# Shared experts of the first MoE layer computed over pairs of tiles with the weights stationary, and one pair of four moved to the start of the kernel

## The chip, the cores and the metric

The kernel runs on one NeuronCore of one Trainium2 chip. The metric is the device time of one execution in microseconds (us). TensorE is called PE, VectorE DVE, ScalarE ACT, GpSimd POOL, and SP is the engine whose queue issues most of the DMAs. Each engine runs its own instruction list in order and waits on semaphores.

## The reference, cut to what matters

Two layers, each an attention and a mixture of experts, over 1024 tokens (4 sequences of 256) of width 256. The change touches only the experts of layer 0:

```python
def _swiglu(t, wa, wb, wo):
    h = silu(t @ wa.T) * (t @ wb.T)
    return h @ wo.T

scores = softmax(t @ gate_w.T)               # 16 experts
weights, indices = top_k(scores, 2)
for e in range(16):                          # routed experts, INTER = 176
    y += _swiglu(t, w1[e], w3[e], w2[e]) * w_e[:, None]
z = _swiglu(t, sw1, sw3, sw2)                # shared experts, 2 x 176 = 352 wide
return y + z
```

Here `t` is the layer's input normalised per token. Everything is in float32.

## The kernel before, in words

The tokens are 8 tiles of 128. Layer 0's attention (`attns[0]`) runs over 4 batches of 2 tiles, along a list of beats written out by hand (`SCHEDULE`). A step such as `project`, `turn`, `max` or `settle` is put on a beat, and every engine walks the same list and does its part of each step. The first 17 beats fill the pipeline: normalisation of the input tiles (`settle`, on DVE, with a power on POOL), their transposes into `xnT` (`x`), the three projections of batch 0 (`project`, L799), the rotary step on DVE (`turn`, L1411), the split into parts on ACT and POOL (`high`, `rest`), and the DMA round trip (`stage`, `load`). Row maxima (`max`, L1464 and L1471) start at beat 17. Weights of the experts are loaded from beat 30 on, one DMA every second beat (`bulk`).

The normalised tokens are then scattered by expert into 31 slot tiles in DRAM. `experts0` runs rounds n = 0 to 52. In a round PE does `up(n)` (L998, 128 tokens stationary, 352 weight columns moving), `turn_hidden(n - 1)` (L1013, two transposes of the hidden values) and `down(n - 2)` (L1021). ACT does a Silu (L1186) and copies the transposed values, DVE multiplies the two halves (L1774) and evacuates the result of `down` (L1784). Rounds 0 to 30 are the routed slot tiles. Rounds 31 to 46 are the shared experts: 8 tiles times 2 experts, in the same form, with `xnT` as stationary operand, and DVE evacuates the first expert's result (L1788) and adds the second's (L1791).

When all routed results are stored, POOL fetches them back with 16 indirect DMAs (L1302), two for each tile. `combine(t)` on DVE (L1743) adds the two weighted routed rows to the shared result of tile t, ACT applies a Silu, `one(t)` on DVE (L1732) forms the layer's residual and its statistics, and for each pair of tiles a power on POOL, `rescale` and `normalize` (L1369) give the next layer's input. `back_at` puts `combine(t)` at rounds 38, 39, 40, 41, 43, 45, 47 and 49, `one(t)` two rounds and the normalisation three rounds later. From round 45 on the first steps of layer 1's attention (`attns[1].early`) are mixed into the rounds: transposes, projections and turns of batches 0 and 1. On DVE a round is: early steps, `combine`, `one`, `normalize`, then the multiplication and the evacuation. When the rounds end, `attns[1].steps` goes on with row maxima, router and the rest of layer 1.

Of the kernel before, what the change touches and what calls it, by code (L numbers as in the profile page):

```python
# [23 lines left out]
P = 128  # L24
ALU = mybir.AluOpType
# [25 lines left out]

TOKENS = BATCH * SEQ
# [12 lines left out]
         bulk=(30, 2),  # L65
# [20 lines left out]
         + [("up", e, 1) for e in range(EXPERTS0)] + [("down", e, 2) for e in range(0, EXPERTS0, 2)])  # L86
# [114 lines left out]
def program(nc, x_d, consts_d, rope_d, wqkv0_d, wo0_d, lam_d, gn_d, gate0_d, w13_d, w2_d,  # L201
            wqkv1_d, bqk_d, bv_d, wo1_d, bo_d, gate1_d, f1a_d, f1b_d, out_d, x0_slots_d, y0_slots_d, x1_slots_d, y1_slots_d,
            k0_parts_d, q0_parts_d, parts1_d):
    with ExitStack() as ctx:
# [79 lines left out]
        y_back = moe.piece([TILES, TOP, D])  # L284

# [16 lines left out]
        def qk_piece(words, groups):  # L302
# [31 lines left out]
        hidT = work.piece([2, 2, P])  # L334
        x_again = work.piece([TILES, D])
        acc = work.piece([TILES, D])
        gval = work.piece([TILES, D])
# [3 lines left out]
        ld = {n: sem("ld_" + n) for n in ("tables", "cst", "ident", "wqkv", "wqkv_rest", "rope", "wo", "gate", "lam", "gn", "bias", "w13", "w2",  # L341
                                          "x2", "wqkv1", "wo1", "f1")}
# [3 lines left out]
        zeroed = sem("zeroed")  # L346
# [7 lines left out]
        dve_c, act_c, pool_c = sem("dve_chain"), sem("act_chain"), sem("pool_chain")  # L354
# [31 lines left out]
        def attention_state(n, maps, kgroups, vheads, vwidth, kof):  # L386
# [105 lines left out]
            for kind, w in steps:  # L492
# [18 lines left out]
                elif kind == "out":  # L511
                    a.pj.plan_both(("o", w), "act" if n == 0 else "dve")
                elif kind == "max":
# [7 lines left out]
            return a  # L521

# [78 lines left out]
        m0.dn = Ring(banks[6:8], sem("m0_dn_full"), dve=sem("m0_dn_free"))  # L601
# [3 lines left out]
        for n in range(N0):  # L605
            if n < SLOT_TILES0:
                m0.xt.plan_both(n, "act")
            m0.up.plan_both(n, "dve")
            m0.ht.plan_both(n, "act")
            m0.dn.plan_both(n, "dve")  # L610
# [19 lines left out]
        def _(sp):  # L630
# [16 lines left out]
            sp.dma_start(gate[:, :, :], gate0_d).then_inc(ld["gate"], 16)  # L647
            sp.dma_start(gate1[:, :, :], gate1_d).then_inc(ld["gate"], 16)
            sp.dma_start(lamv[:, :, :], lam_d.partition_broadcast(P)).then_inc(ld["lam"], 16)
            sp.dma_start(gn[:, :, :], gn_d).then_inc(ld["gn"], 16)  # L650
            sp.dma_start(tables, consts_d[:, C_TABLES:]).then_inc(ld["tables"], 16)
            def bulk(kind, at, n):
# [4 lines left out]
                elif kind == "up":  # L657
                    sp.dma_start(w13[:, at:at + n], w13_d[:, at:at + n]).then_inc(ld["w13"], 16)
                elif kind == "down":
                    sp.dma_start(w2[0:FH, at:at + n], w2_d[:, at:at + n]).then_inc(ld["w2"], 16)  # L660
                else:
                    sp.wait_ge(zeroed, 1)
# [70 lines left out]
            for n in range(SLOT_TILES0 + 5):  # L733
# [4 lines left out]
                if n == 3:  # L738
                    sp.dma_start(x_again, x_d.rearrange("(t p) d -> p t d", p=P)).then_inc(ld["x2"], 16)
                if n >= 5:  # L740
# [9 lines left out]
            sp.dma_start(wo[:, 0:2, :], wo1_d).then_inc(ld["wo1"], 16)  # L750
# [1116 lines left out]
```

## Time and profile before

| what | us |
|---|---|
| median of 3 runs | 543.9 (542.84 to 544.36) |
| profiled execution, its own time | 546.77 |
| span of its trace | 545.0 |
| PE busy | 440.9 (81%) |
| DVE busy | 325.9 (60%) |
| ACT busy | 188.7 (35%) |
| POOL busy | 184.8 (34%) |

The span runs from the first to the last instruction of the profiled execution; its own time is the device time of the same execution, 1.8 us more. The shares are means over stages with different limits, so the stages are read one by one.

### The profile page before, as it was taken

To read this page: it belongs to the slowest core of one execution; us is meant where nothing else is said; L and a number is where in the kernel's file an instruction comes from. 1 tells how busy PE (TensorE), PEld (TensorE's weight loads), DVE (VectorE), ACT (ScalarE), POOL (GpSimd) and SP (SyncE) were. 2 spreads that over 40 slices of the span, in tenths; PEclk is the share of its full clock that TensorE was granted. 3 is DMA by queue.
4 is the path that set the end of the run, shared out by engine and by line. 5 is a ranking of instruction groups with operands and counts; after the bars stand their busy time and mean duration, and the time that the engine had idled before them with its cause. 6 is when DMAs were issued, how large, how long until landed. Compare 5 with 4: busy or idle time off the path is not lost.

```text
span 545.0 us, 10275 instructions
## 1 busy us (share of the span) xinstructions
PE 440.9 (81%) x3600; PEld 305.3 (56%) x3600; DVE 325.9 (60%) x831; ACT 188.7 (35%) x407; POOL 184.8 (34%) x224
## 2 busy tenths in 40 slices
PE   3456898878898998799999999765594969889960
PEld 2324666544574564477776776553573646577640
DVE  3786647799887765135331338788569566732335
ACT  1101324443444555633453323121103333454212
POOL 2333200353786214004000047243606385411324
PEclk9857979999999999999999999889567989899985
DMA  7340775466496520413332253033623747000114
GB/s 230 95 122 2 232 225 164 139 200 200 124 292 192 158 55 3 135 60 98 108 106 70 77 188 102 10 92 112 176 86 100 220 150 229 27 2 14 62 34 144
DMA packets 50492, 65.87 MB, mean 121 GB/s; under 512 B 8051, under 2 KB 41715, under 8 KB 48907
## 3 DMA queue, kind: packets, MB, share of 16 engines
q1 hardware_dynamic: 48139, 58.93, 35.5%
q0 software_dynamic: 2304, 6.29, 3.6%
q8 instruction: 30, 0.49, 0.4%
q14 instruction: 19, 0.16, 0.1%
HBM read 42.88 MB, written 22.02 MB: 119 GB/s over the span
## 4 chain that ended last, share of the span: by engine, by line
PE 54%; DVE 21%; POOL 7%; issue 6%; DMA 5%; SPq 3%; ACT 2%; POOLq 0%; DVEq 0%; ACTq 0%
PE bank L1010 9%; PE bank L1032 7%; PE bank L905 4%; DVE work L1471 4%; PE bank L912 4%; PE bank L808 3%; PE bank L839 3%; DMA work<-work 3%; PE bank L955 3%; PE bank L933 3%; PE bank L835 3%; POOL x_slots L1297 2%; DVE work L1435 2%; PE bank L793 2%; PE bank L1017 2%
## 5 line engine op out<-in xcount | busy, mean ns | idle before, releaser
L1471 DVE TENSOR_REDUCE work<-bank 128x4 f32<-128x512 f32 (+1 forms) x144 | 96.3, 687 | 61.1 <-PE bank L839 59.2
L1133 ACT ACTIVATE work<-bank 128x512 f32<-128x512 f32 x144 | 84.1, 595 | 105.7 <-PE bank L863 61.8
L835 PE MATMUL bank<-neg_ts,identb 128*128 128x512 bf16 (+1 forms) x144 | 49.2, 341 | 30.8 <-DVE work L1471 24.5
L1097 ACT ACTIVATE work<-bank 128x256 f32<-128x256 f32 (+4 forms) x131 | 51.5, 401 | 60.3 <-PE bank L905 20.7
L1261 POOL TENSOR_TENSOR work<-work 128x512 f32<-128x512 f32 (+1 forms) x20 | 21.3, 1064 | 109.4 <-ACT work L1097 109.2
L912 PE MATMUL bank<-work,cst 128*32 128x256 f32 (+1 forms) x768 | 52.7, 345 | 0.0
L905 PE MATMUL bank<-work 128*32 128x128 f32 (+1 forms) x704 | 49.0, 352 | 3.9 <-POOL work L1252 2.6
L1774 DVE TENSOR_TENSOR work<-work,bank 128x176 f32<-128x176 f32 x47 | 15.8, 336 | 59.6 <-ACT work L1186 59.3
L839 PE MATMUL bank<-work 96*128 96x256 bf16 (+1 forms) x320 | 50.2, 262 | 0.0
L1032 PE MATMUL bank<-moe,work 88*128 (+1 forms) x188 | 50.2, 390 | 0.0
L1010 PE MATMUL bank<-moe,work 128*128 x124 | 42.1, 462 | 0.8 <-ACT work L1097 0.5
L808 PE MATMUL bank<-xnT,wqkv 128*128 128x256 f32 x160 | 40.7, 405 | 2.1 <-ACT xnT L1097 2.1
L1252 POOL TENSOR_SCALAR_AFFINE_SELECT work<-work 128x256 f32<-128x256 f32 (+1 forms) x48 | 23.5, 493 | 55.8 <-ACT work L1133 52.1
L835 PEld LDWEIGHTS bank<-neg_ts,identb 128*128 128x128 bf16 x144 | 15.0, 104 | 48.8 <-issue 38.8
L1278 POOL TENSOR_TENSOR work<-work 128x512 f32<-128x512 f32 x16 | 20.6, 1288 | 57.4 <-issue 38.3
L839 PEld LDWEIGHTS bank<-work 96*128 96x128 bf16 x320 | 30.2, 105 | 14.5 <-issue 2.7
L863 PE MATMUL bank<-work 99*128 99x512 bf16 x96 | 37.1, 389 | 0.0
L860 PE MATMUL bank<-identb,neg_ts 128*128 128x256 bf16 (+1 forms) x96 | 30.2, 314 | 7.0 <-DMA work<-work 5.9
L808 PEld LDWEIGHTS bank<-xnT,wqkv 128*128 128x128 f32 x160 | 31.6, 206 | 7.5 <-ACT xnT L1097 1.8
L1032 PEld LDWEIGHTS bank<-moe,work 88*128 88x128 f32 x188 | 33.1, 196 | 2.9
L1302 POOL DMA_INDIRECT moe<-y_slots,slot x16 | 15.8, 986 | 52.6 <-DMA y_slots<-work 48.0
L905 PEld LDWEIGHTS bank<-work 128*32 128x32 f32 x704 | 19.4, 114 | 24.7 <-issue 14.2
(196 smaller groups left out, 772.9 us busy)
## 6 DMA issues: line engine op xcount, KB each, us to landing
moe<-w_in SPq DMA_DIRECT2D x27, 352.0 KB, 3.9
work<-q_parts SPq DMA_DIRECT2D x48, 128.0 KB, 2.6
x_slots<-wo SPq DMA_DIRECT2D x9, 512.0 KB, 3.9
work<-x_slots SPq DMA_DIRECT2D x31, 128.0 KB, 2.2
y_slots<-work SPq DMA_DIRECT2D x31, 128.0 KB, 1.7
q_parts<-work SPq DMA_DIRECT2D x8, 384.0 KB, 2.7
parts<-work SPq DMA_DIRECT2D x8, 384.0 KB, 2.8
moe<-parts SPq DMA_DIRECT2D x24, 128.0 KB, 2.6
```

The source lines that it names most:

```text
L808: mm = nc.tensor.matmul(a.pj.bank(key)[:, c * SEQ:(c + 1) * SEQ], wqkv[:, k, col + c * P:col + (c + 1) * P], xnT[:, k, 2 * b:2 * b + 2, :] ...
L835: nc.tensor.matmul(view[:, :, half * P:half * P + P], identb[:, :], neg_ts[:, :].unsqueeze(1).to_broadcast([P, len(ms), P]), start=True, s ...
L839: mm = nc.tensor.matmul(view[:, u, :], qk[0:STACK, m, half * P:half * P + P], qk[0:STACK, a.maps + a.kof(m), 0:n], start=False, stop=True, ...
L860: nc.tensor.matmul(view[:, :, 0:P], neg_ts[:, :], identb[:, :].unsqueeze(1).to_broadcast([P, len(ms), P]), start=True, stop=False, skip_gr ...
L863: nc.tensor.matmul(view, qk[0:DEEP, a.maps + j, keys * P:keys * P + P], qk[0:DEEP, ms[0]:ms[-1] + 1, t0:t0 + n], start=False, stop=True, s ...
L905: mm = nc.tensor.matmul(a.po.bank(key)[q:q + QUAD, o0 + t0:o0 + SEQ], value_columns(a, b, keys, j, r), moving[r], start=(first and keys == ...
L912: mm = nc.tensor.matmul(sums[q:q + QUAD, t0:SEQ], pick_of(a, j), moving[r], start=(j == 0 and keys == 0), stop=(j == a.units - 1 and keys ...
L1010: mm = nc.tensor.matmul(m0.up.bank(n)[:, 0:2 * F0], x_t, w, start=(k == 0), stop=(k == KD - 1))
L1032: mm = nc.tensor.matmul(m0.dn.bank(n)[:, 0:D], hidT[0:FH, n % 2, f, :], w, start=(f == 0), stop=(f == 1))
L1097: return nc.scalar.activation(dst, src, ACT.Copy)
L1133: nc.scalar.activation(pT[at % 6], a.st.bank(w)[:, :], ACT.Exp, scale=SCALE)\
L1471: nc.vector.tensor_reduce(here[:, first:first + len(ms), half], a.s.bank((b, q))[:, :].rearrange("p (m s) -> p m s", s=n), AX_X, ALU.max, ...
```

## The change

The shared experts are cut into 16 chunks instead of 16 rounds. A chunk is one pair of tiles (256 tokens), one of the two shared experts and one half (88) of its 176 hidden values. `shared_up` keeps the weights stationary (128 x 88) and moves 256 tokens, so that the hidden values come out already transposed; one bank holds both factors. ACT applies the Silu to 88 x 256 (`shared_silu`), DVE multiplies in place (`shared_hidden`), and `shared_down` adds its product into one bank that holds both tiles of the pair; the bank is summed over the pair's four chunks. There is no `turn_hidden` for a chunk, and DVE evacuates nothing: once for each pair ACT copies 128 x 512 from the bank into `acc`.

The first pair's four chunks go to beats 7 to 13 of layer 0's attention, beside the first projections, in banks 4 to 7. Their sum is copied to `early_out`, stored in DRAM (`shared_d`) and loaded back into `acc` beside `x_again`. The shared weights (`w13` and `w2` of experts 16 and 17) are therefore loaded at the start, by two DMAs ahead of the input tiles 4 to 7, and three `bulk` DMAs fall away. The other 12 chunks are rounds 31 to 42. `combine` moves to rounds 37 to 42, 45 and 46, the early steps of layer 1 start two rounds earlier (the transposes at round 43), and the loop has 50 rounds instead of 53. The Silu of `combine` is written in place, so `gval` is gone. Several semaphores of small loads are merged (`late`, `experts`, `bias`).

```diff
-         bulk=(30, 2),
+         bulk=(30, 2), shared=(((7, 8, 9), (8, 9, 10), (9, 10, 11), (10, 11, 12), 13),),
...
-         early=(44, 0, 3, 4, 4, 5, 9, 9, 10)),
+         early=(42, 0, 3, 4, 4, 5, 9, 9, 10)),
...
+CHUNKS = 2 * SHARED
+COMBINE = (6, 7, 8, 9, 10, 11, 14, 15)
+ROUNDS0 = 50
...
-         + [("up", e, 1) for e in range(EXPERTS0)] + [("down", e, 2) for e in range(0, EXPERTS0, 2)])
+         + [("up", e, 1) for e in range(E0)] + [("down", e, 2) for e in range(0, E0, 2)])
...
+            for g, at in enumerate(c.get("shared", ())):
+                for k, (up, hidden, down) in enumerate(at[0:CHUNKS]):
+                    put(up, "shared_up", CHUNKS * g + k)
+                    put(hidden, "shared_hidden", CHUNKS * g + k)
+                    put(down, "shared_down", CHUNKS * g + k)
+                put(at[CHUNKS], "shared_out", g)
...
+        sh.up = Ring(banks[4:7], sem("sh_up_full"), dve=sem("sh_hidden"))
+        sh.bank = banks[7]
...
-            return [t for t in range(TILES) if max(SLOT_TILES0 + 7 + t, SLOT_TILES0 + 4 + 2 * t) + lag == n]
+            return [t for t, at in enumerate(COMBINE) if SLOT_TILES0 + at + lag == n]
...
-        N0 = SLOT_TILES0 + SHARED * TILES
+        N0 = SLOT_TILES0 + CHUNKS * (TILES // 2 - AHEAD)
...
             sp.dma_start(masks, consts_d[:, C_KEPT:C_TABLES]).then_inc(ld["cst"], 16)
+            sp.dma_start(w13[:, E0:], w13_d[:, E0:]).then_inc(ld["shared"], 16)
+            sp.dma_start(w2[0:FH, E0:], w2_d[:, E0:]).then_inc(ld["shared"], 16)
             for g in range(2, TILES // 2):
                 x_pair(g)
...
+                    elif kind == "shared_out":
+                        sp.wait_ge(sh.out, w + 1)
+                        sp.dma_start(shared_d[w * SEQ:(w + 1) * SEQ, :].rearrange("(t p) d -> p t d", p=P),
+                                     early_out.rearrange("p (t d) -> p t d", d=D)).then_inc(sh.kept, 16)
...
+                if a.n == 0 and key == (0, 0, 0):
+                    sh.up.wait_drained(pe)
+                    pe.wait_ge(sh.out, AHEAD)
...
+            def shared_up(bank, k):
+
+                g, c = divmod(k, CHUNKS)
+                part, f = divmod(c, 2)
+                for u in range(2):
+                    col = u * F0 + f * FH
+                    for d in range(KD):
+                        mm = nc.tensor.matmul(bank[0:FH, u * SEQ:(u + 1) * SEQ], w13[:, E0 + part, d, col:col + FH],
+                                              xnT[:, d, 2 * g:2 * g + 2, :], start=(d == 0), stop=(d == KD - 1))
+                return mm
+
+            def shared_down(bank, hidden, k):
+
+                part, f = divmod(k % CHUNKS, 2)
+                for u in range(2):
+                    mm = nc.tensor.matmul(bank[:, u * D:(u + 1) * D], hidden[0:FH, k % 3, u * P:(u + 1) * P],
+                                          w2[0:FH, E0 + part, f, :], start=(k % CHUNKS == 0 and u == 0),
+                                          stop=(k % CHUNKS == CHUNKS - 1), skip_group_check=True)
+                mm.then_inc(sh.down, 1)
...
-                    if 1 <= n <= N0:
+                    if 1 <= n <= SLOT_TILES0:
                         turn_hidden(n - 1)
...
+            def shared_silu(bank, hidden, k):
+
+                if k >= 3:
+
+                    act.wait_ge(sh.down, k - 2)
+                nc.scalar.activation(hidden[0:FH, k % 3, :], bank[0:FH, 0:SEQ], ACT.Silu).then_inc(sh.silu, 1)
...
+                if SLOT_TILES0 + 2 <= n < N0 + 2 and chunk_at(n - 2) % CHUNKS == CHUNKS - 1:
+                    g = chunk_at(n - 2) // CHUNKS
+                    act.wait_ge(sh.down, CHUNKS * (g + 1))
+                    copy(acc[:, 2 * g:2 * g + 2, :].rearrange("p t d -> p (t d)"), m0.dn.bank(("shared", g))[:, :])\
+                        .then_inc(m0.dn.free["act"], 1)
...
+            def shared_hidden(ring, key, hidden, k):
+
+                dve.wait_ge(sh.silu, k + 1)
+                half = hidden[0:FH, k % 3, :]
+                nc.vector.tensor_tensor(half, half, ring.bank(key)[0:FH, SEQ:2 * SEQ], ALU.mult).then_inc(ring.free["dve"], 1)
...
-                        if part == 0:
-                            nc.vector.tensor_copy(acc[:, t, :], src).then_inc(m0.dn.free["dve"], 1)
-                        else:
-                            dve.wait_ge(*m0.dn.emptied(j - 1))
-                            nc.vector.tensor_tensor(acc[:, t, :], src, acc[:, t, :], ALU.add).then_inc(m0.dn.free["dve"], 1)
```

## Rows read from the trace of the kernel before

**Rows 1.** The page: the engines' shares of the chain that ended last.

```profile
PE 54%; DVE 21%; POOL 7%; issue 6%; DMA 5%; SPq 3%; ACT 2%; POOLq 0%; DVEq 0%; ACTq 0%
```

**Rows 2.** Stages: stretch, length, busy PE, PEld, DVE, ACT, POOL, clock, DMA.

```profile
312.00:333.00 21.00, 21.00 (x94) 15.46 (x93) 8.89 (x24) 5.98 (x20) 9.97 (x11) 1.00 0.47 151
...
333.20:345.00 11.80, 8.08 (x36) 5.30 (x35) 11.07 (x30) 2.94 (x9) 9.10 (x9) 1.00 0.27 76
...
386.20:404.00 17.80, 16.24 (x70) 13.63 (x71) 8.90 (x29) 2.29 (x4) 6.46 (x5) 0.50 0.38 109
404.00:430.00 26.00, 18.54 (x194) 13.05 (x193) 19.69 (x45) 7.17 (x14) 11.49 (x16) 0.80 0.48 150
```

**Rows 3.** Chain that ended last, shared rounds: start, length, what.

```profile
312.37 1.19 PE bank L1010 x4
...
328.26 1.18 PE bank L1010 x4
329.44 0.22 PE bank L1017 x2
329.66 0.87 PE bank L1032 x4
```

**Rows 4.** Chain that ended last: a projection twice, then transposes and their copy.

```profile
41.17 2.38 PE bank L808 x8
...
57.18 1.73 PE bank L808 x8
...
350.08 0.45 PE bank L780 x4
350.56 0.61 ACT xnT L1097
```

**Rows 5.** DVE's groups of instructions from 328.6 to 386.3 us: busy, mean ns, idle before.

```profile
L1774 DVE TENSOR_TENSOR work<-work,bank 128x176 f32<-128x176 f32 x9 | 3.0, 333 | 0.6 <-ACT work L1186 0.5
...
L1791 DVE TENSOR_TENSOR work<-bank,work 128x256 f32<-128x256 f32 x6 | 2.5, 418 | 1.6 <-PE bank L1032 1.6
```

**Rows 6.** DVE's timeline: the first combine and the four longest waits; idle in brackets.

```profile
328.64 0.99 DVE L1747 SCALAR_TENSOR_TENSOR work<-moe,weight,work 128x256 f32<-128x256 f32 x2
...
353.34 1.66 DVE L1435 SCALAR_TENSOR_TENSOR work<-bank,bqk,rope_q 128x256 f32<-128x256 f32 x4 [2.45 <-PE bank L808]
...
364.25 0.42 DVE L1791 TENSOR_TENSOR work<-bank,work 128x256 f32<-128x256 f32 x1 [1.23 <-PE bank L1032]
...
372.40 1.66 DVE L1435 SCALAR_TENSOR_TENSOR work<-bank,bqk,rope_q 128x256 f32<-128x256 f32 x4 [1.43 <-PE bank L808]
...
384.73 0.16 DVE L1349 TENSOR_TENSOR small<-small 128x2 f32<-128x2 f32 x1 [0.81 <-POOL small L1223]
```

**Rows 7.** POOL's timeline: the first of 16 fetches, and the power behind the last.

```profile
319.98 1.05 POOL L1302 DMA_INDIRECT moe<-y_slots,slot  x1 [47.98 <-DMA y_slots<-work]
...
340.34 0.75 POOL L1223 TENSOR_TENSOR small<-small 128x2 f32<-128x2 f32 x1
```

**Rows 8.** Timeline of the start: PE's three projections, its next work, DVE's steps.

```profile
10.06 7.88 PE L808 MATMUL bank<-xnT,wqkv 128*128 128x256 f32 x24 [0.78 <-ACT xnT L1097]
...
22.48 0.16 DVE L1349 TENSOR_TENSOR small<-small 128x2 f32<-128x2 f32 x1 [2.50 <-POOL small L1223]
...
23.92 1.28 DVE L1431 TENSOR_TENSOR work<-bank,rope_q 128x512 f32<-128x512 f32 x2
...
25.26 1.11 PE L780 MATMUL bank<-cst,xres 128*128 128x128 f32 x4 [6.42 <-DVE work L1431]
...
43.92 0.69 DVE L1471 TENSOR_REDUCE work<-bank 128x2 f32<-128x512 f32 x1 [2.01 <-PE bank L839]
```

**Rows 9.** DMA view of the first 16 us: what its queues moved.

```profile
DMA packets 3072, 3.13 MB, mean 196 GB/s; under 512 B 768, under 2 KB 2560, under 8 KB 3072
```

**Rows 10.** Chain that ended last: the `rows` round trips at two places.

```profile
189.71 2.91 DMA work<-work
...
209.45 1.84 DMA work<-work
```

More of the change, by code:

```diff
@@ L50 @@
 TOP = 2
+AHEAD = 1
 TOKENS = BATCH * SEQ
@@ L334, in program @@
         hidT = work.piece([2, 2, P])
+        work.at = 16 * SEQ
+        late_hidden = work.piece([3, SEQ])
         x_again = work.piece([TILES, D])
         acc = work.piece([TILES, D])
-        gval = work.piece([TILES, D])
         assert work.at <= 40 * SEQ
-        ld = {n: sem("ld_" + n) for n in ("tables", "cst", "ident", "wqkv", "wqkv_rest", "rope", "wo", "gate", "lam", "gn", "bias", "w13", "w2",
-                                          "x2", "wqkv1", "wo1", "f1")}
+        ld = {n: sem("ld_" + n) for n in ("cst", "ident", "wqkv", "wqkv_rest", "rope", "wo", "late", "bias", "experts",
+                                          "x2", "shared", "wqkv1", "f1")}
         out_sem = sem("out_sem")
@@ L975, in attention @@
                         down(w)
+                    elif kind == "shared_up":
+                        if w == 0:
+                            pe.wait_ge(ld["shared"], 32)
+                        pe.wait_ge(*a.pj.emptied(("x", w // CHUNKS)))
+                        sh.up.wait_free(pe, w)
+                        shared_up(sh.up.bank(w), w).then_inc(sh.up.full, 1)
+                    elif kind == "shared_down":
+                        if w % CHUNKS == 0 and w:
+                            pe.wait_ge(sh.out, w // CHUNKS)
+                        pe.wait_ge(*sh.up.emptied(w))
+                        shared_down(sh.bank, early_hidden, w)
                     elif kind == "value":
@@ L1021, in down @@
                 def down(n):
+                    if n >= SLOT_TILES0:
+                        k = chunk_at(n)
+                        pe.wait_ge(*m0.up.emptied(n))
+                        if k % CHUNKS == 0:
+                            m0.dn.wait_free(pe, ("shared", k // CHUNKS))
+                        shared_down(m0.dn.bank(("shared", k // CHUNKS)), late_hidden, k)
+                        return
                     pe.wait_ge(*m0.ht.emptied(n))
@@ L1097, in copy @@
                 return nc.scalar.activation(dst, src, ACT.Copy)
+            def shared_silu(bank, hidden, k):
+                if k >= 3:
+                    act.wait_ge(sh.down, k - 2)
+                nc.scalar.activation(hidden[0:FH, k % 3, :], bank[0:FH, 0:SEQ], ACT.Silu).then_inc(sh.silu, 1)
             def attention(a, steps):
                 for kind, w in steps:
-                    if kind == "x":
+                    if kind == "shared_up":
+                        sh.up.wait_full(act, w)
+                        shared_silu(sh.up.bank(w), early_hidden, w)
+                    elif kind == "shared_out":
+                        if w:
+                            act.wait_ge(sh.kept, 16 * w)
+                        act.wait_ge(sh.down, CHUNKS * (w + 1))
+                        copy(early_out, sh.bank[:, :]).then_inc(sh.out, 1)
+                    elif kind == "x":
                         a.pj.wait_full(act, ("x", w))
@@ L1171, in _ @@
             rows_turned(0)
-            for n in range(N0 + 6):
+            for n in range(ROUNDS0):
                 for i in back_at(n, 1):
                     act.wait_ge(m0.sum, i + 1)
-                    nc.scalar.activation(gval[:, i, :], acc[:, i, :], ACT.Silu).then_inc(m0.g, 1)
+                    nc.scalar.activation(acc[:, i, :], acc[:, i, :], ACT.Silu).then_inc(m0.g, 1)
                 attention(attns[0], beside_experts(attns[0], n))
                 attention(attns[1], early_beside(n))
-                if n > N0:
-                    continue
                 if n + 1 < SLOT_TILES0:
                     rows_turned(n + 1)
-                if n < N0:
+                if SLOT_TILES0 <= n < N0:
+                    m0.up.wait_full(act, n)
+                    shared_silu(m0.up.bank(n), late_hidden, chunk_at(n))
+                elif n < SLOT_TILES0:
                     m0.up.wait_full(act, n)
```

134 lines of the change are left out of this document (73 added, 61 removed).

## The prediction

> **What bounds the kernel now.** I read the page's chain first, then the chain in order of time, then the stages, and last the timelines of DVE, POOL and PE where the change sits. The chain lies on PE for 54% and on DVE for 21% [rows 1], but it changes hands by stage, and that decides what this change is worth. From round 31 (312.4 us) the chain is PE alone: PE is busy for 21.0 of 21.0 us, at the full clock [rows 2], and one shared round is 1.19 for `up`, 0.22 for the transposes and 0.87 for `down`, 2.27 us from one to the next [rows 3]. When `combine` and `one` come in, DVE takes over: from 333.2 to 345 us it is busy for 11.07 of 11.80 us while PE falls to 8.08 [rows 2]. From there to 386.2 us the time is DVE's in-order work, broken by a few waits, for a projection, a `down` or a power [rows 6]. So work taken off DVE behind 328.6 us is worth its full length, and work taken off PE there is worth little. At the start the chain passes through DVE too; PE has nothing to do for 6.42 us up to 25.26 [rows 8].
>
> **PE's own work grows.** A chunk's `shared_up` is four matmuls of 128 x 256, which is just what `project` does: 1.73 at the full clock, 2.38 where part of it ran at the lower one [rows 4]. `shared_down` is two matmuls of 256 columns with 88 rows, as the old `down`: 0.87 [rows 3]. A chunk is 2.60 us against 2.27, 41.6 against 36.3 for all 16. Only because four chunks (10.4 us) leave the rounds does PE's part there fall, to 31.2 us. Rounds 31 to 36 come before the first combine and bound on PE: from 312.37, round 31 takes 1.73 + 0.22 + 0.87 = 2.82 (it still turns tile 30), five more take 13.0, and round 37 starts at 328.2. The first combine was at 328.64 in round 38 [rows 6], so it comes 0.35 us earlier: the slower rounds eat nearly the whole round that is saved. `down(30)` comes 0.9 us later (two longer `up`, one pair of transposes less), so the last store, the 16 fetches (from 319.98) and the power behind them (340.34 to 341.09) [rows 7] come 0.9 later, the power's end at 342.0. DVE, by the count below, asks for that power at about 342.0 in round 41. The slip is covered, with no margin.
>
> **DVE from the first combine on.** Evacuations: L1791 and L1788 have six each in that stretch, at 0.42 [rows 5]; 11 of the 12 lie behind the first combine, and they go to ACT as two 128 x 512 copies (ACT is busy for 2.94 of 11.80 us there [rows 2]): -4.6 us, or -3.9 if each is worth only the 0.35 by which the next instruction follows it. Multiplications: nine of 0.333 [rows 5] become six of about 0.42 (the price of the 128 x 256 operation with a bank as operand in the same rows): -0.5. `combine`, `one`, `normalize`, the turns and the next layer's values stay.
>
> DVE's waits: the four long ones sum to 2.45 + 1.23 + 1.43 + 0.81 = 5.9 us [rows 6]. In the new order the one for `down` falls away with the evacuation. The others have successors, which no row shows, so I follow the steps. For batch 0, the normalisation of tiles 0 and 1 ends near 345.0; transposes (0.45), ACT's copy (0.61, behind the Silu of `combine(5)`, which lets it start near 346.8) and a projection (1.73) [rows 4] end near 349.2, while DVE is busy until 348.3 with `combine(5)`, `one(3)` and the last multiplication: 0.9, or 1.9 if the clock has fallen. For batch 1, the projection needs the bank that the values' DVE step empties, with only `combine(7)` (0.99) between: 0.8 at the full clock, 2.5 at half; its second projection costs 0 to 1.2. A wait for a power remains, 0.7 for 0.81. Together 2.4 to 6.3; I take the middle, 4.35, because PE has long pauses there and some of this will run at the low clock: -1.55, between -3.5 and +0.4. Against that, rounds 37 and 38 are longer than DVE's work in them: idle 2.60 - 0.99 - 0.42 = 1.2 each, where before it was 2.27 - 0.99 - 0.33 - 0.42 = 0.53: +1.4. With the earlier start of 0.35 the rounds end 4.6 + 0.5 + 1.55 - 1.4 + 0.35 = 5.6 us earlier (bounds 2.95 and 7.55). What follows (row maxima, router) hangs on that end and moves with it; the loads of batch 0's parts start with the turns, which move as far.
>
> **The start.** Two loads of 1.08 MB in all join 3.13 MB that land in the first 16 us [rows 9]. They stand on SP ahead of input tiles 4 to 7 (0.52 MB) and the small loads. Even at the mean rate of 196 GB/s, which counts the empty ends, they and all that is ahead of them, some 3.6 MB, are there by 18.4 us; the busy part is faster. PE meets `shared_up` 0 after two of its three projections, near 16 us (all three end at 17.94 [rows 8]), and the third is queued behind two chunks: 17.94 + 2 x 1.73 = 21.4, before DVE takes it at 23.92 [rows 8]. So waiting for the weights costs nothing up to 18.5 us. DVE's multiplications 0 and 1 fit in its 2.50 us wait before 22.48 [rows 8]; 2 and 3 stand ahead of the next `settle`, on the chain: 2 x 0.42 = +0.85. ACT's switch of tables for the Silu falls into its idle time. SP waits at `shared_out` for the copy (multiplication 3 ends near 26.8, two `down` and the copy later it is 29), with `stage` of the third pair queued behind it, whose turn from 23.92 on still has the split on ACT and POOL ahead: nothing. In return PE no longer pauses from 18.9 to 25.3, so it may keep the full clock into the scores and the projection of batch 1: that projection's 2.38 becomes 1.73 [rows 4], and DVE's 2.01 wait at 43.92 [rows 8] may halve. I put this at -1.05, between 0 and -2.0: the start gives -0.2 (+0.85 to -1.15). Three bulk loads fewer: the round trip at 189.71 takes 2.91 beside the last of them, 1.84 at 209.45 when they are done [rows 10]: -0.5 (0 to -1.1).
>
> **Sum.** -5.6 - 0.2 - 0.5 = -6.3 on the profiled execution's own 546.77 (span 545.0): 540.5. That execution lies 2.9 above the median of 543.9, so for the median 537.6. The bounds added up give -9.8 and -2.1: 534.1 to 541.8. A change within 0.3% (1.6 us) can't be told from none.
>
> **Rivals.** (1) *The tail gains more.* If all waits take their lower end and DVE's work behind each turn no longer meets POOL's, the tail gives 8 to 11: 532 to 535. For it: in the old order PE was held up by DVE and DVE then by PE, twice. Against it: the turns keep the same neighbours.
>
> (2) *The gain is lost to the low clock.* With PE less busy behind 344 us all four projections and the transposes run at 1.2 GHz. A projection then takes 3.46; the sum has half of that for some, the rest adds about 3 us: 540.7, and 542.4 if the start gives +0.85 and the loads nothing. For it: the clock is 0.50 from 386.2 to 404, behind DVE's stretch [rows 2]. Against it: in the old rounds PE recovered before each pair of projections. The Trainium skill (TensorE: Matmul & The Clock Gate, Part 1: The HAM clock gate) says that the throttled clock is the default and activity releases it; by that rule taking work off PE here is a loss in itself. The rows of 386.2 to 404 agree with it, and it is this rival's time that it would give.
>
> (3) *Slower.* The same mechanism behind the rounds: at 404 to 430 PE recovers to a mean of 0.80 and is busy 18.54 of 26 us [rows 2]. If it starts that stage from a longer pause and stays at 0.50, 18.54 x 0.80 / 0.50 = 29.7 us of matmuls no longer fit: +4 to +10, from 541 to 548, slower from the point at which it costs more than 7.9. Against it: the sequence there is the old one, only earlier. The other way to be slower, the weights' landing, costs 1 us for each us behind 18.5 and would have to reach 26.4.
>
> (4) *It does nothing*: DVE's stretch ends at the same time because the fetches on POOL bound it. They end at 341.2, but by the count above the last combine comes near 362; only the first power has no margin. That would be 543.2.
>
> **Chances.** Forecast 0.55, (1) 0.15, (2) 0.18, (3) 0.10, (4) 0.02. Under 542.3 (faster by over 0.3%): 0.55 + 0.15 + two thirds of (2) + a little of (3) = 0.84. Within 0.3%: 0.08. Slower: 0.08. Range 532.5 to 542.0: it cuts off the far part of (1) and the ends of (2), (3) and (4), about 0.2.
>
> **What the new profile would show.** Shared rounds 2.60 us apart, round 37 at 328; no evacuation on DVE behind the routed rounds, six multiplications; the rounds' end near 380.5 instead of 386.2; the first fetch near 320.9; four chunks between 16 and 28.5 with no PE pause over 2 us, and DVE's third `settle` some 0.85 later. Wrong if the projections of the early steps take 3.5 each, if DVE waits for the weights or the parked rows, or if what is gained at 380 is given back before 430.

## The result, and the profile after

The changed kernel takes 549.12 us (median of 14 runs, 546.11 to 552.86) against 544.86 (14 runs) for the kernel before on the same chip: ratio 1.0078, 95% interval 1.0050 to 1.0105. It is slower by 0.8%; the forecast was 537.6. The profiled execution took 548.91, its span is 547.0 us, and the share of the chain on POOL has grown while PE's and DVE's have shrunk [rows 1]. The chain's shares on the page of after:

```profile
PE 53%; DVE 18%; POOL 10%; issue 7%; DMA 6%; SPq 3%; ACT 2%; POOLq 0%; DVEq 0%; ACTq 0%
```

Stages of after (start:end, length, busy PE, PEld, DVE, ACT, POOL, clock, DMA share, GB/s), to be held against [rows 2]:

```profile
333.00:345.00 12.00, 12.00 (x57) 9.27 (x55) 9.40 (x27) 3.71 (x10) 9.73 (x11) 1.00 0.34 98
345.00:360.00 15.00, 11.06 (x38) 8.41 (x36) 11.50 (x24) 1.60 (x4) 5.29 (x5) 0.77 0.00 0
360.00:388.00 28.00, 8.43 (x34) 6.33 (x34) 21.11 (x55) 4.10 (x8) 9.89 (x11) 0.66 0.41 120
```

Up to 345 us PE is now the full engine and DVE has slack, the opposite of before. From 345 to 388 neither is full: PE is busy for 19.49 of 43 us, DVE for 32.61. Something makes them wait for each other. The chain of after names it (start, length, what):

```profile
347.84 0.49 DVE work L1851
348.36 0.42 ACT work L1262
348.78 0.49 ACT xnT L1168
349.32 6.59 PE bank L845 x16
...
369.18 0.40 DVE work L1851
369.60 0.50 DVE work L1851
370.12 0.42 ACT work L1262
370.54 0.49 ACT xnT L1168
371.08 3.79 PE bank L845 x8
374.99 1.67 DVE work L1528 x4
```

The same sequence stands there twice: DVE's `combine` (L1851), its Silu on ACT (L1262), ACT's copy of the layer-1 transposes (L1168), the projection (L845). The copy needs nothing from that Silu; it stands behind it in ACT's list, and the Silu waits for a `combine` that DVE reaches late. ACT's timeline of after shows it (the bracket is the idle time before and what ended it); the transposes of the second pair were done on PE at 365.10, and their copy began 5.35 us later:

```profile
348.36 0.42 ACT L1262 ACTIVATE work<-work 128x256 f32<-128x256 f32 x1 [3.54 <-DVE work L1851]
348.68 0.58 ACT L1168 ACTIVATE xnT<-bank 128x512 f32<-128x512 f32 x1
...
370.12 0.42 ACT L1262 ACTIVATE work<-work 128x256 f32<-128x256 f32 x1 [2.88 <-DVE work L1851]
370.45 0.58 ACT L1168 ACTIVATE xnT<-bank 128x512 f32<-128x512 f32 x1
```

DVE pays for both. Its timeline of after, against the waits of [rows 6]:

```profile
329.63 1.00 DVE L1851 SCALAR_TENSOR_TENSOR work<-moe,weight,work 128x256 f32<-128x256 f32 x2
...
343.85 0.16 DVE L1442 TENSOR_TENSOR small<-small 128x2 f32<-128x2 f32 x1 [0.55 <-POOL small L1316]
...
353.23 1.66 DVE L1528 SCALAR_TENSOR_TENSOR work<-bank,bqk,rope_q 128x256 f32<-128x256 f32 x4 [2.91 <-PE bank L845]
...
356.02 1.66 DVE L1528 SCALAR_TENSOR_TENSOR work<-bank,bqk,rope_q 128x256 f32<-128x256 f32 x4 [0.34 <-PE bank L845]
...
374.99 1.66 DVE L1528 SCALAR_TENSOR_TENSOR work<-bank,bqk,rope_q 128x256 f32<-128x256 f32 x4 [4.91 <-PE bank L845]
...
385.48 0.16 DVE L1442 TENSOR_TENSOR small<-small 128x2 f32<-128x2 f32 x1 [0.81 <-POOL small L1316]
```

I call the time from the first `combine` to layer 1's first row maximum *the stretch*. Before it was 328.64 to 386.17, 57.5 us, DVE busy for 47.12; after, 329.63 to 388.99, 59.4 us, DVE busy for 45.04. So DVE has 2.1 us less work and 3.9 us more idle time. The other part of the loss lies at the start: the first row maximum of layer 0 is at 34.92 against 33.56, the first turn of batch 1 at 46.28 against 44.52, the first routed `up` at 230.34 against 228.64. From the end of the stretch to the end of the kernel it is 158.0 us against 158.8.

### The profile page after: what moved, and what is told of

Its sections match the earlier page's. It is cut to its first block, busy times and chain, and to the rows that moved or that the text cites. A ratio compares the mean times of both kernels' runs of the same rounds, so it can differ in the third digit from the quotient of the medians.

```text
span 547.0 us, 10247 instructions
## 1 busy us (share of the span) xinstructions
PE 447.2 (82%) x3632; PEld 311.9 (57%) x3632; DVE 323.0 (59%) x815; ACT 189.6 (35%) x397; POOL 185.1 (34%) x224
## 4 chain that ended last, share of the span: by engine, by line
PE 53%; DVE 18%; POOL 10%; issue 7%; DMA 6%; SPq 3%; ACT 2%; POOLq 0%; DVEq 0%; ACTq 0%
PE bank L1078 7%; PE bank L1104 5%; PE bank L945 5%; PE bank L845 4%; PE bank L952 4%; PE bank L876 4%; DVE work L1564 3%; POOL moe L1395 3%; PE bank L872 3%; PE bank L1015 3%; PE bank L993 3%; DMA work<-work 3%; POOL x_slots L1390 2%; PE bank L830 2%; PE bank L903 2%
## 5 line engine op out<-in xcount | busy, mean ns | idle before, releaser
L1168 ACT ACTIVATE work<-bank 128x256 f32<-128x256 f32 (+4 forms) x118 | 47.2, 409 | 53.3 <-PE bank L945 20.4
L845 PE MATMUL bank<-xnT,wqkv 128*128 128x256 f32 x160 | 45.7, 441 | 8.5 <-ACT xnT L1168 8.5
L845 PEld LDWEIGHTS bank<-xnT,wqkv 128*128 128x128 f32 x160 | 34.9, 227 | 15.4 <-ACT xnT L1168 8.4
L1880 DVE TENSOR_TENSOR work<-work,bank 128x176 f32<-128x176 f32 x31 | 10.5, 338 | 50.6 <-ACT work L1274 50.4
L1395 POOL DMA_INDIRECT moe<-y_slots,slot x16 | 16.0, 1001 | 53.3 <-DMA y_slots<-work 48.7
L1104 PE MATMUL bank<-moe,work 88*128 x124 | 31.9, 379 | 0.0
L952 PEld LDWEIGHTS bank<-work,cst 128*32 128x32 f32 x768 | 25.7, 117 | 10.0 <-issue 2.7
```

Of the source, the lines that this page charges most:

```text
L845: mm = nc.tensor.matmul(a.pj.bank(key)[:, c * SEQ:(c + 1) * SEQ], wqkv[:, k, col + c * P:col + (c + 1) * P], xnT[:, k, 2 * b:2 * b + 2, :] ...
L952: mm = nc.tensor.matmul(sums[q:q + QUAD, t0:SEQ], pick_of(a, j), moving[r], start=(j == 0 and keys == 0), stop=(j == a.units - 1 and keys ...
L1104: mm = nc.tensor.matmul(m0.dn.bank(n)[:, 0:D], hidT[0:FH, n % 2, f, :], w2[0:FH, bass.ds(chosen[n], 1), f, :], start=(f == 0), stop=(f == 1))
L1168: return nc.scalar.activation(dst, src, ACT.Copy)
L1395: nc.gpsimd.indirect_dma_start(dst, None, slots_d, bass.IndirectOffsetOnAxis(ap=slot, axis=0))\
```

## The experiments

Three theories. *Order*: ACT's copies stand behind Silus that wait for late combines. *Clock*: PE, with less to do, runs the early projections at the lower level. *Start*: the early pair delays layer 0, and this is not made up. Each is a rival of the others; the first four kernels (on one chip, before 545.13) take one at a time.

**e1_act_order**: on ACT, the calls of the two attentions go ahead of the Silus.

```diff
+                attention(attns[0], beside_experts(attns[0], n))
+                attention(attns[1], early_beside(n))
                 for i in back_at(n, 1):
                     act.wait_ge(m0.sum, i + 1)
                     nc.scalar.activation(acc[:, i, :], acc[:, i, :], ACT.Silu).then_inc(m0.g, 1)
-                attention(attns[0], beside_experts(attns[0], n))
-                attention(attns[1], early_beside(n))
```

> The changed kernel, but ACT does the early steps of layer 1 ahead of the Silu of combine in each round. Theory A (order): the copies of the transposes, for both batches, stand on ACT behind a Silu whose combine comes late on DVE; with them ahead, the first projection pair starts near 348.2 us instead of 349.3, and the second 1.1 earlier still plus 1.9, when the bank is freed by the step of the values: the rounds end 3.0 us earlier (386.1 instead of 389.07), and the time falls by about 3. Theory B (clock): the projections still run at the low clock (6.6 and about 5.9 us a pair). If the order is no cause, nothing moves by more than 1 us.

Measured: 546.87, ratio 1.0022 (0.9992 to 1.0052). The stretch is 54.8 us instead of 59.4. In PE's timeline the first early projection waits 0.69 instead of 1.74, but the second still 4.22, now for DVE's step that empties the values' bank (L1553):

```profile
350.45 3.72 PE L845 MATMUL bank<-xnT,wqkv 128*128 128x256 f32 x16 [0.69 <-ACT xnT L1168]
...
368.83 5.38 PE L845 MATMUL bank<-xnT,wqkv 128*128 128x256 f32 x16 [4.22 <-DVE work L1553]
```

Order is a large part. This execution also ran the first projection at the full clock (3.72 against 6.57), so not all of the 4.6 us is the order's.

**e2_kept**: e1, and that step of DVE one round earlier.

```diff
-         early=(42, 0, 3, 4, 4, 5, 9, 9, 10)),
+         early=(42, 0, 3, 4, 5, 5, 9, 9, 10)),
```

> The same as with ACT's order changed, and the step of the values on DVE moved one round earlier, ahead of combine(6). Theory A: the projections of batch 1 wait for its bank, so they start near 366.7 instead of 371.08 and DVE's wait of 4.91 us there falls below 1; the rounds end 5.6 us earlier than in the changed kernel, 2.6 earlier than with ACT's order alone. Theory B (clock alone): at most the 3 us of the order change remain, since the projections stay at half clock.

Measured: 546.45, ratio 1.0009 (0.9979 to 1.0039), stretch 55.8 us. The bank is no longer late, but the copy now stands behind the Silu of `combine(6)`, and DVE's wait is 2.56, not below 1 as I expected:

```profile
350.26 6.69 PE L845 MATMUL bank<-xnT,wqkv 128*128 128x256 f32 x16 [0.69 <-ACT xnT L1168]
...
369.50 5.62 PE L845 MATMUL bank<-xnT,wqkv 128*128 128x256 f32 x16 [3.46 <-ACT xnT L1168]
```

One wait was exchanged for another of the same kind. The first projection has e1's instructions and e1's pause of 0.69 before it, and takes 6.69 instead of 3.72.

**e3_warm**: after's order, with matmuls that nobody reads (7 and 8 around the transposes of pair 0, 20 and 26 around those of pair 1).

```diff
+            def warm(count):
+                for _ in range(count):
+                    nc.tensor.matmul(banks[5][:, :].rearrange("p (m s) -> p m s", s=P), identb[:, :],
+                                     neg_ts[:, :].unsqueeze(1).to_broadcast([P, 4, P]), start=True, stop=True)
...
                         turn_rows(a, w)
+                        if a.n == 1 and w < 2:
+                            warm((8, 26)[w])
...
+                    if n in (43, 47):
+                        warm(7 if n == 43 else 20)
                     attention(attns[1], early_beside(n))
```

> The changed kernel with matmuls whose result nobody reads put into PE's pauses around the early projections (7 before and 8 behind the first transposes, 20 and 26 around the second), orders unchanged. Theory B (clock): the four projections run at 1.73 us each instead of 3.3, 3.3, 3.8 and 2.15; DVE's waits of 2.91 and 4.91 fall by about 2.2 each, and the time by 4.6. Theory A (order alone): the projections start no earlier and DVE's waits shrink only by what the projections shorten; if that is hidden, the time stays within 1 us of the changed kernel.

Measured: 546.02, ratio 1.0009 (0.9983 to 1.0035). Both projections take 3.72, and DVE's waits for them fall from 2.91 and 4.91 to 1.13 and 3.12, but no further: what is left is the order's. The stretch is 56.0, 3.4 below after's. The two theories each own a part of the same waits.

**e4_start**: two of the early pair's multiplications on DVE go behind the next `settle`.

```diff
-shared=(((7, 8, 9), (8, 9, 10), (9, 10, 11), (10, 11, 12), 13),),
+shared=(((7, 8, 9), (8, 9, 10), (9, 12, 12), (10, 12, 13), 14),),
```

> The changed kernel with the early chunks' multiplications 2 and 3 on the beat behind the third settle (where DVE waits for the power), their down steps on beats 12 and 13 and the copy on beat 14. Theory C (start): these two and the wait for a Silu between them are 1.36 us on the chain, so row maxima begin at 33.6 instead of 34.9 us and the time falls by 1.3. Rival (weights): what delays the start is the landing of the shared weights at 15.88, which this doesn't change: no difference at 34.9.

Measured: 547.84, ratio 1.0038 (1.0015 to 1.0062). The first maximum is at 34.16, 0.8 earlier than in after (the ten profiles with the early pair and without this edit have it between 34.37 and 36.02), but the wait behind it grows from 2.41 to 2.96; the tail is after's (stretch 59.5).

**e5_order, e6_ahead0, e7_no_early, e8_after_again** (before 545.13). e5 is e2 with pair 1's transposes one round earlier as well (the cut shows it against after):

```diff
-         early=(42, 0, 3, 4, 4, 5, 9, 9, 10)),
+         early=(42, 0, 3, 4, 5, 6, 9, 9, 10)),
```

> The second layer's attention calls stand ahead of the Silu of the combines on ScalarE (as in e1), and the transposes of token pair 1 are issued one round earlier than in e2, so that their copy stands ahead of Silu of combine 6 too. Theory of order: the last copy no longer stands behind any Silu; VectorE's waits for the two projections fall from 2.91 and 4.91 us (after) to at most 2.5 each even at the low granted clock, the stretch from the first combine to the end of the rounds is 53 to 55 us (59.4 in after, 54.8 in e1), and the time is 544 to 547 us. Theory of the clock alone: with both projections at 1.2 GHz (5.4 to 6.7 us each) the stretch stays at 56 us or more and the time at 547 or more. Theory of the start: first max at 34.4 to 35.2 as in the other runs with the early pair, so 0.9 to 1.6 us stay lost whatever the end does.

Measured: 544.71, ratio 0.9984 (0.9955 to 1.0013). The stretch is 53.3 us, 6.1 less than in after, although both projections ran mostly at the low clock. DVE's two waits:

```profile
352.10 1.66 DVE L1528 SCALAR_TENSOR_TENSOR work<-bank,bqk,rope_q 128x256 f32<-128x256 f32 x4 [1.00 <-PE bank L845]
...
369.72 1.66 DVE L1528 SCALAR_TENSOR_TENSOR work<-bank,bqk,rope_q 128x256 f32<-128x256 f32 x4 [0.77 <-PE bank L845]
```

So the order theory holds: two small edits, ACT's order and the list of early steps, give back 6.1 us of the stretch, and the change is then level with before.

e6 is the new form alone, with no early pair: four pairs behind the routed rounds.

```diff
-AHEAD = 1
+AHEAD = 0
...
-COMBINE = (6, 7, 8, 9, 10, 11, 14, 15)
+COMBINE = (6, 7, 10, 11, 14, 15, 18, 19)
...
-         early=(42, 0, 3, 4, 4, 5, 9, 9, 10)),
+         early=(44, 0, 3, 4, 4, 5, 9, 9, 10)),
```

> The new form of the shared experts alone: all four pairs of tiles run as chunks behind the routed rounds, 16 rounds instead of 12, none beside the first projections, and the expert weights are loaded where before had them. Theory of order: at the tail x0 and x1 are copied in rounds in which no Silu stands ahead of them, so the projections' waits on VectorE are 2.5 us or less, the VectorE evacuations are gone, and the time is 541 to 545 us, at or below before. Theory of the start: the first max is at 33.6 as in before (34.9 in after). Theory of the clock: PE is busy with chunks until the projections, as in before, so both pairs run at full clock (3.7 us each). Rival, that the new form itself is slow: rounds 31 to 46 take longer than 2.6 us each and the time is over 547 us.

Measured: 548.82, ratio 1.0072 (1.0041 to 1.0103). My expectation (541 to 545) was wrong and its rival nearly right: rounds that PE sets are still 2.60 apart, but there are 16, and a pair's sum is there only when its fourth chunk is. The last `combine` starts at 382.38 (369.10 in after, 377.77 in before), although both projections take 3.72. In this schedule the form alone loses; only the chunks that leave the rounds pay for it.

e7 leaves the early chunks out, with after's tail and the weights loaded where before has them (the cut shows two of its places):

```diff
-         bulk=(30, 2), shared=(((7, 8, 9), (8, 9, 10), (9, 10, 11), (10, 11, 12), 13),),
+         bulk=(30, 2),
...
-                    sp.dma_start(acc[:, 0:2 * AHEAD, :], shared_d.rearrange("(t p) d -> p t d", p=P)).then_inc(ld["x2"], 16)
+                    sp.dma_start(acc[:, 0:2 * AHEAD, :], x_d[0:AHEAD * SEQ, :].rearrange("(t p) d -> p t d", p=P)).then_inc(ld["x2"], 16)
```

> After without the chunks of the first pair beside the first projections: they are left out, and the first pair's sums are taken as rows of x instead, so that the tail is that of after and the start that of before. Theory of the start: first max at 33.6 (34.9 in after) and the time is 1.2 to 1.8 us below after's, 547 to 548 us: still slower than before by 2.5 us or more, since the tail keeps its waits of 2.9 and 4.9 us. Rival, that the start's delay is made up before the experts begin: the time is after's within 0.5 us. Rival, that the early chunks are the whole of the loss: the time is at or below before's.

Measured: 546.04, ratio 1.0011 (0.9978 to 1.0044); first maximum at 33.66, as before. Even without the early pair's cost, after's tail wins nothing. The time is lower than expected, so the early pair costs more than its 1.3 us at the first maximum.

e8 is after, profiled once more.

> After once more, unchanged, for what scatters between executions. If the granted clock of the early projections hangs on the program, both pairs again take 6 to 6.7 us at 1.2 GHz; if it hangs on chance, as e1 (3.72) and e2 (6.69) with the same instructions ahead of it suggest, one of them may take 3.7. First max at 34.8 to 35.2 and the first routed round within 229 to 232.5 us.

Measured: 544.46, first routed `up` at 228.08. The waits ahead of the projections are 2.92 and 4.76 and the stretch is 59.4, as in after. The rest of the single execution was quicker than any of the 14 timed ones, so a single time says little here; the stretch says more.

**e9_warm, e10_warm_late, e11_all, e12_after_timed** (before 546.45). e9 is e5 with unread matmuls, fewer in all than in e3, as its pauses are shorter (6 and 2, 22 and 7); e10 adds 36 ahead of the third scores of layer 1, where PE stands idle and then runs scores and logits at 0.50; e11 adds e4's edit.

```diff
                         turn_rows(a, w)
+                        if a.n == 1 and w < 2:
+                            warm((2, 7)[w], banks[5])
...
+                        if a.n == 1 and w == (0, a.by_share[2]):
+                            warm(36, banks[6])
                         scores(a, *w)
...
+                    if n in (43, 46):
+                        warm(6 if n == 43 else 22, banks[5])
                     attention(attns[1], early_beside(n))
```

> e5 with 37 matmuls that nothing reads put on TensorE around the two early projections (6 before and 2 behind the transposes of pair 0, 22 before and 7 behind those of pair 1). Theory of the clock: both projections take 3.7 us (5.4 and 6.0 in e5), VectorE's waits for them (1.00 and 0.77) fall to nothing, the stretch from the first combine to the first layer-1 max is 51.5 to 52.5 us (53.3 in e5), and the time is 1 to 1.8 us below e5's, 543 to 544.5. Theory that order was all: the stretch stays at 53.3 and the time at e5's, since VectorE's own work is the bound once the copies are early.

Measured: 542.01, ratio 0.9929 (0.9900 to 0.9959). Both projections take 3.7, DVE's waits for them are gone, and the stretch is 51.5.

> e9 with 36 more unread matmuls ahead of the third scores of the second layer, where TensorE stood 8.95 us in e5 before scores and logits at a clock of 0.50. Theory of the clock: the logits take 3.4 us instead of 6.8, VectorE's wait for the scores behind them falls from 6.59 to 3.0 to 3.6 us, and the time is 2.5 to 4 us below e9's, 540 to 542 us. Rival, that the clock falls all the same, or that the later softmax of the logits is not on the path: the time is e9's within 1 us.

Measured: 538.82, ratio 0.9888 (0.9846 to 0.9929). PE's timeline of e10: the 36 unread matmuls (L1022) fill the pause and the logits (L830) take 3.68 instead of 6.83 in e5; DVE's wait behind them is 3.17 instead of 6.59:

```profile
375.38 8.59 PE L1022 MATMUL bank<-neg_ts,identb 128*128 128x512 bf16 x36
...
385.50 3.68 PE L830 MATMUL bank<-gate,xnT 128*128 128x8 f32 x32
```

> e10 with the early chunks' multiplications on VectorE put one to three beats later, as in e4. Theory of the start: first max at 34.2 to 34.5 instead of 35.0, and 0.3 to 0.8 us less in all than e10, unless VectorE's wait for the scores that stand behind the first projections grows by the same, as it grew from 2.41 to 2.96 in e4: then the time is e10's within 0.3 us.

Measured: 538.75, ratio 0.9879 (0.9836 to 0.9921): e10's time. The first maximum is at 33.64, as in before; with e4 these are the two earliest of the 12 profiles with the early pair, so the multiplications' place is what delayed it. Nothing of this shows in the time. The comparison is loose, as the 36 unread matmuls took 10.15 us here and 8.59 in e10.

> After unchanged, timed beside before on this chip, to see how far the size of the loss hangs on the chip: the ratio is 1.003 to 1.010. Its tail shows the same waits as the other two profiles of after, 2.9 and 4.8 to 4.9 us ahead of the first reads of the two projections, whatever the granted clock in them; these waits come from the order, so they do not scatter by more than 0.3 us.

Measured: 551.49, ratio 1.0095 (1.0060 to 1.0131). The second wait is 4.90 again, the first 2.69 with a quicker projection (5.29); the stretch is 59.3.

**e13_before_late, e14_late_no_early, e15_late_again** (before 545.72). e13 is the kernel before with 42 unread matmuls at the same place; e14 is e10 without the early pair (e7's edit); e15 is e10.

```diff
                     elif kind == "max":
+                        if a.n == 1 and w == (0, a.by_share[2]):
+                            warm(42, banks[6])
                         scores(a, *w)
```

> Before, with 42 unread matmuls ahead of the third scores of the second layer, where TensorE stood 10.63 us: the part of e10's gain that has nothing to do with the change. Theory of the clock: VectorE's wait behind the logits falls from 6.59 to 3.2 us and the time by 3 to 4 us, to 0.993 to 0.995 of before. Then what the mended change itself is worth is e10 against this kernel, 0.988 against 0.994. Rival, that e10's gain there needs the change: the time is before's within 0.3%.

Measured: 543.77, ratio 0.9971 (0.9942 to 0.9999). The gain needs nothing of the change, but it is half of what I expected: in the middle of the logits the clock fell again (5.19 us, DVE's wait 4.99):

```profile
387.14 5.19 PE L793 MATMUL bank<-gate,xnT 128*128 128x8 f32 x32
```

> e10 without the chunks of the first pair beside the first projections (left out; the first pair's sums are rows of x instead), so that e10's tail stands behind before's start. If the early pair costs what the first max shows (1.3 us, at most 1.8 us at the first turned projection), this is 1.3 to 1.8 us below e10, ratio to before 0.985 to 0.986. If it costs what the timed runs of e7 against after suggest (3.6 to 4.6 us), it is 3.5 us or more below, ratio 0.980 to 0.982.

Measured: 536.18, ratio 0.9824 (0.9781 to 0.9866).

> e10 once more, timed on the same chip beside e13 and e14: ratio to before 0.985 to 0.992 as in e10, and the stretch from the first combine to the first layer-1 max 51.5 us again.

Measured: 539.98, ratio 0.9896 (0.9860 to 0.9932), stretch 51.5. The clock of the logits was not e10's: the same 36 unread matmuls took 9.79 us and the logits 4.49.

```profile
386.60 4.49 PE L830 MATMUL bank<-gate,xnT 128*128 128x8 f32 x32
```

So e14 is 3.8 us below e15: the early pair costs that, with an uncertainty of some 3 us from the two intervals. It is the price of all that comes with the pair, the early loads of the shared weights included; no kernel takes these apart. Their first maxima are at 33.53 and 34.62, their first routed `up` at 228.34 and 230.41. And e15 is 0.75% below e13: that is the mended change with its two projections at the full clock.

## Why the prediction was wrong

**What held.** The shared rounds are 2.60 us apart. Counted from the first shared `up` (313.93 against 312.37), the first `combine` is 0.57 earlier (0.35 forecast) and the first fetch 0.85 later (0.9 forecast; 322.39 less 1.56 against 319.98). The idle time in rounds 37 and 38 is 1.26 each (1.2 forecast). The shared experts' evacuations are gone from DVE. The weights came in time: PE waits 0.33 us for them ahead of the first chunk, at 15.88.

**The step that failed first: "DVE's waits", -1.55 between -3.5 and +0.4.** The four long waits of before summed to 5.9 us [rows 6]; after, 0.55 + 2.91 + 0.34 + 4.91 + 0.81 = 9.5, so +3.6 (+2.7 if before's shorter waits of 0.40 and 0.53 are counted too). Two things were wrong in it, and e3, which has after's order at the full clock, tells them apart.

The first is the order. For batch 1 I counted the bank that DVE must empty and `combine(7)` as DVE's work only, and missed that ACT's copy stands behind that combine's Silu: DVE waits 3.12 in e3 where I had 0.8. For batch 0 I had counted the Silu of `combine(5)`. The copy was to start near 346.8, which is 348.4 with the 1.56 us by which this profile reaches the shared rounds later, and it started at 348.68; the wait in e3 is 1.13 where I had 0.9. With the 0.55 for the first power, which the sum had at nothing, e3's waits are 5.6 where the full clock was to give 2.4.

The second is the clock. From e3's 5.6 to after's 9.5 it adds 3.9, the whole width of my range of 2.4 to 6.3; the sum had taken half of it.

A better order hides most of both. e1, e2 and e5 show it: with the copies ahead of all Silus and the bank emptied earlier, the waits fall to 1.00 and 0.77 although the projections still take 5.41 and 5.97 us, and the stretch falls by 6.1 us.

**DVE's work, -4.6 and -0.5: measured -2.1.** The evacuations' 5.0 us (12 of 0.42 [rows 5]) went, but other instructions grew. Groups of DVE in the stretch of after (busy, mean ns); in before the same `normalize` took 4.3 us, the same product of the turns 2.5:

```profile
L1462 DVE TENSOR_SCALAR moe<-xres,small 128x256 f32<-128x256 f32 x8 | 5.9, 779 | 0.1
...
L1533 DVE TENSOR_TENSOR work<-work 128x256 f32<-128x256 f32 x4 | 3.0, 758 | 0.0
...
L1443 DVE TENSOR_TENSOR small<-small 128x2 f32<-128x2 f32 x4 | 1.5, 374 | 0.1
```

The timeline of after shows why at its last `normalize`: each slow one ends with, or just behind, an instruction of POOL's split.

```profile
385.53 1.15 POOL L1354 TENSOR_TENSOR work<-work 128x512 f32<-128x512 f32 x1
385.68 1.02 DVE L1443 TENSOR_TENSOR small<-small 128x2 f32<-128x2 f32 x1
...
386.74 0.62 POOL L1356 CAST work<-work 128x512 bf16<-128x512 f32 x1
386.94 0.45 DVE L1445 TENSOR_TENSOR small<-small 128x2 f32<-128x2 f32 x1
387.42 1.65 DVE L1462 TENSOR_SCALAR moe<-xres,small 128x256 f32<-128x256 f32 x2
387.45 1.15 POOL L1358 TENSOR_TENSOR work<-work 128x512 bf16<-128x512 f32 x1
```

A product of 128 x 2 takes 1.02 us here and 0.16 alone, and ends at 386.70 as POOL's ends at 386.68. In before POOL made this second split at 380.70 and the power behind it, and the last `normalize` ran alone (0.74 at 385.52). In after POOL's list has the power first (384.75), then the split, and `normalize` follows the power: the two now meet, in e5 as well (1.65 at 382.13). The sentence that the turns "keep the same neighbours" was wrong. The Trainium skill (SBUF — State Buffer, SBUF: two separate sides) states that GpSimd and VectorE, for instructions with two inputs in SBUF among others, take a shared pair of ports in turn, one holding it for a whole instruction; these rows agree, 1.02 against 0.16.

The new order also ended one such meeting. In before two of the eight `combine` stood behind a turn and took 1.89 us beside POOL's split; in after all take 1.0, and `combine` falls from 9.5 to 7.7 us in the stretch. So the growth elsewhere is larger than the net figure tells. The second of the two in before:

```profile
377.65 1.21 POOL L1265 TENSOR_TENSOR work<-work 128x512 bf16<-128x512 f32 x1
377.77 1.89 DVE L1747 SCALAR_TENSOR_TENSOR work<-moe,weight,work 128x256 f32<-128x256 f32 x2
```

**The start, -0.2: measured +1.4 to +2.9 in the profiles and +3.8 in time.** Two things failed. The delay of two multiplications was sized at 0.85; with the wait for the last chunk's Silu (0.56) it is 1.36. DVE's timeline of after, ahead of `settle` at 27.27:

```profile
25.96 0.41 DVE L1779 TENSOR_TENSOR moe<-moe,bank 88x256 f32<-88x256 f32 x1
26.93 0.42 DVE L1779 TENSOR_TENSOR moe<-moe,bank 88x256 f32<-88x256 f32 x1 [0.56 <-ACT moe L1175]
```

And the clock was kept only in part. PE stands for 3.02 us before 35.75; the mean of 30 to 40 us is 0.71 (0.50 in before), but batch 1's projection takes 2.77 in the chain (2.38 in [rows 4]), and DVE waits 2.41 for the scores behind it instead of 2.01 [rows 8]. So the term of -1.05 was +0.4. Of the -0.5 for the three bulk loads nothing shows: from the first turn of batch 1 to the first routed `up` it is 184.1 us in both kernels. e11 speaks against the multiplications as the whole: with the first maximum back at 33.64 the time did not move. Over all profiles the first routed `up` lies at 228.08 to 232.53 (mean 231.0, 12 profiles) with the early pair and at 226.65 to 229.32 (mean 228.1, five) without. What makes the difference between 46 and 230 us, where the engines' work is the same, stays open. In 11 of the 12 the granted clock of 110 to 140 us is 0.94 and in three of the five 1.00, which is a hint and no proof.

**The rivals.** Rival 2, the low clock, happened, but on top of the order: both projections of after ran mostly at a granted clock of 0.50, which is 1.2 GHz (means of 0.56 and 0.62; 6.57 and 5.94 us in all, 3.72 at 2.4 GHz in e1). Four kernels separate the two: the stretch is 59.4 in after, 56.0 with the full clock alone (e3), 53.3 with the order alone (e5) and 51.5 with both (e9). So the clock costs 3.4 us in after's order and 1.8 in the mended one (0.55% of the time by the ratios of e5 and e9, from two chips and with intervals that touch). With PE kept at work ahead of them the projections take 3.7 us in e9, at a granted clock of 1.00. The Trainium skill's rule that activity releases the clock (TensorE: Matmul & The Clock Gate, Part 1: The HAM clock gate) agrees with e9. For the logits it is not as simple: 3.68 us in e10, but 4.49 in e15, the same kernel, and 5.19 in e13. Nor do the rows of 386.2 to 404 simply agree with the rule, as the prediction says: the low level follows a pause of PE there, but then PE is busy for 16.24 of 17.80 us and stays at 0.50 [rows 2]. Rival 3, the clock from 404 to 430, did not: the time behind the stretch is no longer than before's. Rival 4 came true only as the 0.55 us that DVE waits for the first power, the "no margin" of the sum.

**The balance.** Of the change's +4.3 us (1.0078), the early pair makes 3.8 (e14 against e15); after's tail without it gives +0.6 (e7, with 1.8 either way by its interval) where the sum had -5.6. With the order mended the tail gains 0.94% on after (0.9984 against 1.0078, the intervals on different chips), some 5.1 us, and without the early pair's 3.8 us it would stand at -4.6 against before. This is an estimate from three differences, near the -5.6 of the sum.

**A version that beats both** is e10: 0.9888 and 0.9896 of before in two measurements. 0.3% of this is to be had in the kernel before as well (e13). The best time, e14's, leaves the early pair's work out altogether; it says what another home for that pair would be worth at most.

## What to carry to other kernels

When work moves between engines, write down for each in-order engine what now stands ahead of the next instruction that another engine waits for; here a copy behind a Silu behind a late `combine`, at a low clock, used up a gain of some 5 us. Work put into a pause of a chain is only free if none of its instructions on any engine stands ahead of the chain's next one, and a duration read from one neighbourhood does not hold when POOL works at the same moment. Where PE pauses ahead of a bound piece, unread matmuls are a cheap test of what the clock costs, if the trace is read for whether they held it.

## What the runs showed of the hardware

The same 16 matmuls behind the same pause of 0.69 us took 3.72 us in e1 and 6.69 in e2: one profile does not tell which level a projection after a pause will get. Unread matmuls (36 in 8.59 us) held e10's clock at 1.00 through the logits; in e15, the same kernel, the 36 took 9.79 us at a mean clock of 0.81 and the logits ran at 0.80. In e13, 42 in 9.23 us at 1.00, ahead of a pause of 1.80, held it only for part of the logits (mean 0.68). DVE's 128 x 2 product took 1.02 us instead of 0.16 beside a POOL instruction of 1.15 us. Three profiles of one kernel (after, e8, e12) put the first routed `up` at 230.34, 228.08 and 232.37, while the stretch, 59.4, 59.4 and 59.3, hardly moved.
